# DLRM tower on one core: the last hot lot moved, layer 2 in halves around the Gram products, one-hot pieces by one instruction, three T banks

## The chip, the cores and the metric

The kernel runs on one NeuronCore of a Trainium2 chip. The metric is the device time of the whole program in microseconds (us), from one launch.

## What is computed

A batch of 2048 samples goes through the interaction part and the top network of a DLRM. 26 tables are looked up (rows of 128 floats), the dense row is put in front, all pairs of the 27 rows are multiplied, and three layers follow:

```python
e = stack([tbl_f[ids[:, f]] for f in range(26)], axis=1)
combined = concatenate([dense[:, None, :], e], axis=1)        # 2048 x 27 x 128
inter = einsum("bnd,bmd->bnm", combined, combined)[:, triu_i, triu_j]   # 351 pairs
h = concatenate([dense, inter, dense], axis=1)                # 607 columns
h = maximum(h @ W_top1 + b_top1, 0)                           # 512
h = maximum(h @ W_top2 + b_top2, 0)                           # 256
y = h @ W_top3
```

## The kernel before, in words

**Tiling.** The batch is cut into 8 steps of 256 samples, each of two sides of 128. The program is written engine by engine; semaphores order the engines, and each engine takes its instructions in the order written. There is no scheduler.

**Cold tables.** The 17 largest tables are gathered: POOL issues one indirect DMA for each table and side (L286, 34 a step, 272 in all), 128 rows of 128 floats each into `rows`. With the dense row these are 18 slots a side, in 5 groups of 4, 4, 4, 4 and 2. PE transposes one group at a time into a bank of PSUM (`transpose_group`, L322), ACT copies the bank into `featT` (`copy_cold`, L441), where the 27 vectors of each sample lie side by side, transposed. POOL gathers a group of the next step once PE has transposed the same group of this step.

**Hot tables.** The 9 smallest tables (7 of 1000 rows, 2 of 1250) stay in SBUF, split into a high and a low part (`low`, L552, in the first step). They form 5 lots, of 2, 2, 2, 1 and 2 tables. DVE makes the one-hot rows of a lot in pieces (`piece`, L568): nine pieces a step, seven of 2048 and two (lot 4) of 2560 elements a partition, in a ring of 3 buffers; each instruction compares the ids with the row numbers of one chunk. So a piece before is 4, 5 or 8 instructions. PE multiplies table chunks by the one-hot piece (`hot_lot`, L309), ACT copies the result to `featT` (L450).

**T banks.** Cold groups and hot lots share the banks `bankT0` to `bankT3`, in the order of `VISITS` (L81). PE waits until the visit before on the same bank is copied.

**Interaction and layers.** `products` (L335) makes the Gram matrices of a side by 128x2 small matmuls in groups of 32 rows (256 in the profile's rows), into the bank `gram`. Side 0's need all of side 0 and hot lot 4 in `featT`; side 1's need every group. DVE transposes `gram` (L576) and copies the triangle into `pairs` (L582); side 1's products wait for that transpose of side 0. PE transposes the pairs (L345) and runs layer 1 (L354, L356), layer 2 (L366) and layer 3 (L373) of the step *before* (`b = i - 1`) between the groups of step `i`; ACT applies bias and relu (L470, L476) and takes the result (L482).

**Order on PE in a step** (L377 to L409): T(0,0), hot 0, T(0,1), hot 1, T(0,2), pairs, hot 2, T(0,3), half of layer 1, T(0,4), T(1,0), hot 3, T(1,1), other half of layer 1, T(1,2), hot 4, layer 2, products 0, T(1,3), T(1,4), layer 3, products 1, where T(s,q) is group q of side s. Steps 0 and 1 are written out, steps 2 to 7 are a loop on PE; after it come the pairs and layers of step 7 alone.

## Time and profile before

| | us |
|---|---|
| median of 3 runs | 399.37 |
| lowest and highest | 399.32, 402.51 |
| the profiled execution | 397.04 |
| its span, first to last instruction | 395.2 |

The numbers of the trace come from the profiled execution. PE is the matmul side of TensorE and PEld its weight loads; consecutive matmuls overlap in their rows, so a row's length is more than its start-to-start distance. PEclk is the granted clock of TensorE as a share of 2.4 GHz. A wait in brackets behind a row is the idle time of the engine ahead of it, with what ended it. Steps are told by the start of T(0,0) on PE: 67.5, 115.3, 163.0, 206.6, 250.2, 293.6 and 337.1 us for steps 1 to 7.

### The profile page before, as it was taken

The numbers are of one execution on the slowest core, as the hardware profiler recorded it, in microseconds if no ns is written. First come the engines' busy times: TensorE is split into PE (matmuls) and PEld (weight loads), VectorE is DVE, ScalarE is ACT, GpSimd is POOL, SyncE is SP. The second block draws the span as 40 slices with busy tenths as digits, with TensorE's granted clock in tenths as the row PEclk, the third lists the DMA queues.
The fourth block names the chain that finished last, engine by engine and source line by source line (L and its number), as shares of the span: only waits on it lengthen the run. The fifth ranks groups of instructions, "written<-read, shape, count | busy, mean of one in ns | idle before, by whom it ended". The sixth has DMA issues, their size and how long they took to land.

```text
span 395.2 us, 13672 instructions
## 1 busy us (share of the span) xinstructions
PE 342.5 (87%) x6064; PEld 311.3 (79%) x6064; DVE 177.3 (45%) x493; ACT 165.8 (42%) x258; POOL 280.4 (71%) x280
## 2 busy tenths in 40 slices
PE   0575775999879997799989998999989998999976
PEld 0574765999669995799869996899869996999764
DVE  0789333753227531482337442581348531760110
ACT  2475413364235633155325643356235633365412
POOL 6878777777777777777777777777777777777000
PEclk9998699899889999999999999999999999999999
DMA  7999411422224322333114222333124321111000
GB/s 188 279 265 321 114 50 56 111 86 85 56 69 122 74 74 57 89 100 92 47 53 117 81 83 53 94 91 95 53 65 122 90 56 50 50 47 53 7 2 0
DMA packets 19351, 35.56 MB, mean 90 GB/s; under 512 B 6030, under 2 KB 9238, under 8 KB 19323
## 3 DMA queue, kind: packets, MB, share of 16 engines
q0 software_dynamic: 8704, 17.84, 16.7%
q1 hardware_dynamic: 10618, 17.34, 15.8%
q8 instruction: 18, 0.29, 0.3%
q14 instruction: 11, 0.08, 0.1%
HBM read 35.15 MB, written 0.01 MB: 89 GB/s over the span
## 4 chain that ended last, share of the span: by engine, by line
PE 79%; POOL 8%; issue 8%; ACT 3%; DMA 1%; DVE 0%; DVEq 0%
PE bankT L309 35%; PE gram L335 14%; PE bankH L356 10%; POOL rows L286 8%; PE bankT L322 8%; PE bankH L366 7%; PE bankH L354 4%; ACT featT L441 2%; PE bankH L345 1%; DMA rows<-in_tbl,idx 1%; PE bankH L373 1%; DMA idx<-in_cold_ids 1%; ACT featT L450 0%; DVE arena L576 0%; ACT arena L470 0%
## 5 line engine op out<-in xcount | busy, mean ns | idle before, releaser
L286 POOL DMA_INDIRECT rows<-in_tbl,idx x272 | 279.5, 1028 | 84.3 <-issue 82.6
L568 DVE TENSOR_SCALAR onehot<-ids_wide,row_no 125x512 fp32r<-125x512 int32 (+1 forms) x336 | 134.9, 468 | 85.9 <-PE bankT L309 81.2
L309 PE MATMUL bankT<-onehot,table_high 125*128 125x256 f32 x608 | 158.5, 298 | 2.0 <-issue 2.0
L309 PE MATMUL bankT<-onehot,table_low 125*128 125x256 f32 x608 | 154.6, 292 | 0.0
L309 PEld LDWEIGHTS bankT<-onehot,table_high 125*128 125x128 f32 x608 | 122.5, 201 | 2.2 <-issue 2.2
L309 PEld LDWEIGHTS bankT<-onehot,table_low 125*128 125x128 f32 x608 | 122.3, 201 | 0.0
L441 ACT COPY featT<-bankT 128x512 f32<-128x512 f32 (+1 forms) x80 | 87.5, 1143 | 76.4 <-PE bankT L322 76.4
L450 ACT COPY featT<-bankT 128x256 f32<-128x256 f32 (+1 forms) x80 | 43.8, 666 | 82.6 <-PE bankT L309 81.9
L335 PEld LDWEIGHTS gram<-featT 128*32 128x32 f32 x4096 | 45.8, 109 | 35.4 <-issue 32.6
L335 PE MATMUL gram<-featT 128*32 128x26 f32 x4096 | 54.5, 195 | 22.1 <-issue 9.9
L322 PE MATMUL bankT<-ident,rows 128*128 128x128 f32 x288 | 45.5, 287 | 23.6 <-DMA rows<-in_tbl,idx 21.4
L576 DVE STREAM_TRANSPOSE arena<-gram 128x832 f32<-128x832 f32 x16 | 16.8, 1050 | 101.6 <-PE gram L335 101.6
L322 PEld LDWEIGHTS bankT<-ident,rows 128*128 128x128 f32 x288 | 34.3, 146 | 27.0 <-issue 16.6
L356 PE MATMUL bankH<-arena,wp 128*128 128x256 f32 x192 | 46.7, 379 | 0.0
L356 PEld LDWEIGHTS bankH<-arena,wp 128*128 128x128 f32 x192 | 36.5, 190 | 5.0
L366 PE MATMUL bankH<-arena,w2s 128*128 128x256 f32 x128 | 29.2, 380 | 0.1
L470 ACT ACTIVATE arena<-bankH,b1s 128x256 f32<-128x256 f32 x32 | 13.4, 471 | 33.6 <-PE bankH L356 33.6
L366 PEld LDWEIGHTS bankH<-arena,w2s 128*128 128x128 f32 x128 | 23.7, 190 | 3.4 <-ACT arena L470 0.5
L354 PE MATMUL bankH<-denseT,wd 128*128 128x256 f32 x64 | 19.2, 381 | 0.6 <-ACT arena L464 0.6
L552 DVE TENSOR_TENSOR table_low<-arena,table_high 125x1024 fp32r<-125x1024 f32 (+1 forms) x9 | 11.3, 1284 | 11.6 <-ACT table_high L433 11.6
L476 ACT ACTIVATE arena<-bankH,b2s 128x256 f32<-128x256 f32 x16 | 6.7, 472 | 18.8 <-PE bankH L366 18.8
L582 DVE COPY pairs<-arena 128x104 f32<-128x104 f32 (+7 forms) x128 | 13.8, 188 | 1.6
(20 smaller groups left out, 64.1 us busy)
## 6 DMA issues: line engine op xcount, KB each, us to landing
ids_wide<-in_hot_ids SPq DMA_DIRECT2D x32, 256.0 KB, 3.7
rows<-in_tbl,idx POOLq DMA_INDIRECT x272, 2.7
arena<-in_tbl SPq DMA_DIRECT2D x7, 448.0 KB
arena<-in_tbl SPq DMA_DIRECT2D x2, 560.0 KB
rows<-in_dense SPq DMA_DIRECT2D x16, 64.0 KB, 2.0
ids_wide<-in_hot_ids SPq DMA_DIRECT2D x8, 128.0 KB, 3.4
wp<-in_w_pairs SPq DMA_DIRECT2D x1, 768.0 KB, 10.6
w2s<-in_w SPq DMA_DIRECT2D x1, 512.0 KB, 10.6
```

What stands on the lines that cost most here:

```text
L286: nc.gpsimd.indirect_dma_start(rows[side][:, slot, :], None, cold[slot - 1][:, :], bass.IndirectOffsetOnAxis(ap=idx[:, i * SIDES + side, s ...
L309: last = nc.tensor.matmul(o, table[h][x][0:R, c, :], onehot[n % RING][0:R, at:at + SB], start=not begun, stop=c == CH[h] - 1 and x == 1, s ...
L322: last = nc.tensor.transpose(bankT[k][:, n * P:(n + 1) * P], rows[side][:, slot, :], ident[:, :])
L335: last = nc.tensor.matmul(gram[a * S:(a + 1) * S, g, 0:N - 1], x[:, at:at + S], x[:, at + 1:at + N], start=True, stop=True)
L354: nc.tensor.matmul(o, wd[:, w], denseT[:, :], start=True, stop=False)
L356: last = nc.tensor.matmul(o, wp[:, c, w], pairsT[:, c, :], start=False, stop=c == C - 1)
L366: last = nc.tensor.matmul(hidden2_at(m), w2s[:, c, w], hid1[:, c, :], start=c == 0, stop=c == M1 - 1)
L441: nc.scalar.copy(by_sample(side)[:, :, group[0]:group[-1] + 1].rearrange("p b n -> p n b"), bankT[k][:, 0:len(group) * P].rearrange("p (n ...
L450: last = nc.scalar.copy(by_sample(side)[:, :, first:first + len(group)].rearrange("p b n -> p n b"), src[:, :, side, :])
L568: last = nc.vector.tensor_scalar(onehot[n % RING][0:R, m * width:(m + 1) * width], ids_wide[0:R, h0:h1, :].rearrange("p h b -> p (h b)"), ...
L576: nc.vector.transpose(square[:, :, :], gram[:, :, 0:N - 1].rearrange("p g j -> p j g"))\
L582: last = nc.vector.tensor_copy(pairs[side][:, at:at + (j1 - j0) * width].rearrange("p (j i) -> p j i", i=width), square[:, j0 - 1:j1 - 1, ...
```

## The change

Four edits. The last hot lot goes ahead of T(1,2). T(1,3) and T(1,4) go ahead of products 0, layer 2 is cut in two halves (by output block), one before and one behind products 0, and layer 3 goes behind products 1; in step 0, which has no layers, only the hot lot moves. `NT` is 3 instead of 4; the fourth bank holds the row numbers, now in PSUM. A one-hot piece is one `tensor_tensor` of the ids (SBUF, repeated over chunks) and the row numbers (PSUM, repeated over samples). On ACT `copy_hot(4)` and the dense copy move along.

```diff
--- before.py
+++ after.py
@@ -77,26 +77,30 @@
     PIECE = max(len(chunks) * len(LOTS[lot]) for lot, chunks in PIECES) * SB
 
 
-    NT = 4
+    NT = 3
     VISITS = [("cold", 0, 0), ("hot", 0, 0), ("cold", 0, 1), ("hot", 0, 1), ("cold", 0, 2), ("hot", 0, 2),
-              ("cold", 0, 3), ("cold", 0, 4), ("cold", 1, 0), ("hot", 0, 3), ("cold", 1, 1), ("cold", 1, 2),
-              ("hot", 0, 4), ("cold", 1, 3), ("cold", 1, 4)]
+              ("cold", 0, 3), ("cold", 0, 4), ("cold", 1, 0), ("hot", 0, 3), ("cold", 1, 1), ("hot", 0, 4),
+              ("cold", 1, 2), ("cold", 1, 3), ("cold", 1, 4)]
     assert len(VISITS) == SIDES * NG + NL
     BANK = [n % NT for n in range(len(VISITS))]
     PER_STEP = [BANK.count(k) for k in range(NT)]
     COLD_PER_STEP = [sum(BANK[n] == k for n, v in enumerate(VISITS) if v[0] == "cold") for k in range(NT)]
 
+    def visits(i):
+        return VISITS
+
     def visit(i, what, side, q):
 
-        n = VISITS.index((what, side, q))
+        n = visits(i).index((what, side, q))
         k = BANK[n]
         return k, i * PER_STEP[k] + BANK[:n].count(k)
 
     def cold_filled(i, side, q):
 
-        n = VISITS.index(("cold", side, q))
+        order = visits(i)
+        n = order.index(("cold", side, q))
         k = BANK[n]
-        return k, i * COLD_PER_STEP[k] + sum(BANK[m] == k for m in range(n + 1) if VISITS[m][0] == "cold")
+        return k, i * COLD_PER_STEP[k] + sum(BANK[m] == k for m in range(n + 1) if order[m][0] == "cold")
 
     ctx = ExitStack()
     with ctx:
@@ -117,7 +121,6 @@
         ident = sb("ident", [P, P])
         sizes = sorted(set(CH))
-        row_no = sb("row_no", [P, sum(sizes)])
...
         bankT = [pb(f"bankT{k}", [P, 512]) for k in range(NT)]
         gram = pb("gram", [P, S, S])
         bankH = [pb(f"bankH{k}", [P, 512]) for k in range(2)]
+        row_no_bank = pb("row_no", [P, sum(sizes), 1])
+        row_no = row_no_bank[:, :, :]
...
@@ -187,9 +192,10 @@
         def by_sample(side):
             return featT[side][:, 0:P * N].rearrange("p (b n) -> p b n", n=N)
 
-        def row_no_of(h, c):
-            k = sum(size for size in sizes if size < CH[h]) + c
-            return row_no[0:R, k:k + 1]
+        def row_no_of(h, chunks):
+
+            k = sum(size for size in sizes if size < CH[h])
+            return row_no[0:R, k + chunks[0]:k + chunks[-1] + 1, :]
 
         def hidden1_at(m):
             return bankH[m // 2][:, (m % 2) * SB:(m % 2 + 1) * SB]
@@ -324,7 +330,7 @@
 
             def products(i, side):
 
-                upto = VISITS.index(("hot", 0, NL - 1) if side == 0 else ("cold", 1, NG - 1))
+                upto = visits(i).index(("hot", 0, NL - 1) if side == 0 else ("cold", 1, NG - 1))
                 for k in range(NT):
                     pe.wait_ge(bankT_free[k], i * PER_STEP[k] + BANK[:upto + 1].count(k))
                 wait(pe, square_ready, i * SIDES + side)
@@ -357,15 +363,15 @@
                 if m % 2:
                     last.then_inc(hid1_full, 1)
 
-            def layer2(i):
-                for m in range(M2):
-                    w = slice(m * P, (m + 1) * P)
-                    for c in range(M1):
-                        if m == 0 and c % 2 == 0:
-                            pe.wait_ge(hid1_ready, i * 2 + (c // 2 + 1))
-                        last = nc.tensor.matmul(hidden2_at(m), w2s[:, c, w], hid1[:, c, :],
-                                                start=c == 0, stop=c == M1 - 1)
-                last.then_inc(hid2_full, 1)
+            def layer2(i, m):
+                w = slice(m * P, (m + 1) * P)
+                for c in range(M1):
+                    if m == 0 and c % 2 == 0:
+                        pe.wait_ge(hid1_ready, i * 2 + (c // 2 + 1))
+                    last = nc.tensor.matmul(hidden2_at(m), w2s[:, c, w], hid1[:, c, :],
+                                            start=c == 0, stop=c == M1 - 1)
+                if m == M2 - 1:
+                    last.then_inc(hid2_full, 1)
 
             def layer3(i):
                 pe.wait_ge(hid2_ready, i + 1)
@@ -397,16 +403,21 @@
                 if not first:
                     layer1(b, 2)
                     layer1(b, 3)
+                hot_lot(i, 4)
                 transpose_group(i, 1, 2)
-                hot_lot(i, 4)
-                if not first:
-                    layer2(b)
+                if first:
+                    products(i, 0)
+                    transpose_group(i, 1, 3)
+                    transpose_group(i, 1, 4)
+                    products(i, 1)
+                    return
+                transpose_group(i, 1, 3)
+                layer2(b, 0)
+                transpose_group(i, 1, 4)
                 products(i, 0)
-                transpose_group(i, 1, 3)
-                transpose_group(i, 1, 4)
-                if not first:
-                    layer3(b)
+                layer2(b, 1)
                 products(i, 1)
+                layer3(b)
 
             for side in range(SIDES):
                 pe.wait_ge(slack_ready, side + 1)
...
@@ -499,13 +511,13 @@
                 copy_hot(i, 3)
                 copy_cold(i, 1, 1)
                 hidden1(b, 1)
+                copy_hot(i, 4)
                 copy_cold(i, 1, 2)
-                copy_hot(i, 4)
-                hidden2(b)
                 copy_cold(i, 1, 3)
                 copy_cold(i, 1, 4)
+                copy_dense(i)
+                hidden2(b)
                 result(b)
-                copy_dense(i)
 
             for h in (0, 1):
                 high(h)
...
@@ -564,11 +576,11 @@
                     dve.wait_ge(onehot_used, (i - 1) * NP + max(m for m in range(NP) if m % RING == n % RING) + 1)
                 h0, h1 = LOTS[lot][0], LOTS[lot][-1] + 1
                 width = (h1 - h0) * SB
-                for m, c in enumerate(chunks):
-                    last = nc.vector.tensor_scalar(onehot[n % RING][0:R, m * width:(m + 1) * width],
-                                                   ids_wide[0:R, h0:h1, :].rearrange("p h b -> p (h b)"),
-                                                   row_no_of(h0, c), None, ALU.is_equal)
-                last.then_inc(onehot_ready, 1)
+                shape = [R, len(chunks), width]
+                made = onehot[n % RING][0:R, 0:len(chunks) * width].rearrange("p (c b) -> p c b", b=width)
+                given = ids_wide[0:R, h0:h1, :].rearrange("p h b -> p (h b)").unsqueeze(1).broadcast_to(shape)
+                nc.vector.tensor_tensor(made, given, row_no_of(h0, chunks).broadcast_to(shape), ALU.is_equal)\
+                  .then_inc(onehot_ready, 1)
 
             def triangle(i, side):
                 dve.wait_ge(gram_full, i * SIDES + (side + 1))
@@ -587,7 +599,7 @@
             for side in range(SIDES):
                 nc.vector.memset(featT[side][:, P * N:P * N + S], 0.0).then_inc(slack_ready, 1)
             dve.wait_ge(row_no_counted, len(sizes))
-            nc.vector.tensor_copy(row_no[:, :], row_no_int[:, :]).then_inc(row_no_ready, 1)
+            nc.vector.tensor_copy(row_no, row_no_int[:, :].unsqueeze(2)).then_inc(row_no_ready, 1)
             dve.wait_ge(row_no_ready, 1)
             made = 0
             for lot in range(NL):
```

Line numbers shift by 6 to 12: L309 becomes L315, L322 L328, L335 L341, L366 L371, L373 L379, L568 L582.

**PE, the end of a step in the loop, before.** The rows begin behind hot lot 4 (`onehot,table_low` is its last matmul; `REGISTER_ALU` rows are bookkeeping of the loop):

```order
L309 MATMUL bankT<-onehot,table_low 128x256
L366 MATMUL bankH<-arena,w2s 128x256 x8
L329 REGISTER_ALU x2
L203 REGISTER_ALU
L335 MATMUL gram<-featT 32x26 x128
L322 MATMUL bankT<-ident,rows 128x128 x6
L373 MATMUL bankH<-arena,w3s 1x256 x2
L203 REGISTER_ALU
L335 MATMUL gram<-featT 32x26 x128
L418 REGISTER_ALU
```

**The same place in the change:**

```order
L315 MATMUL bankT<-onehot,table_low 128x256
L209 REGISTER_ALU
L328 MATMUL bankT<-ident,rows 128x128 x8
L371 MATMUL bankH<-arena,w2s 128x256 x4
L328 MATMUL bankT<-ident,rows 128x128 x2
L209 REGISTER_ALU
L341 MATMUL gram<-featT 32x26 x128
L371 MATMUL bankH<-arena,w2s 128x256 x4
L335 REGISTER_ALU
L209 REGISTER_ALU
L341 MATMUL gram<-featT 32x26 x128
L379 MATMUL bankH<-arena,w3s 1x256 x2
L429 REGISTER_ALU
```

All ten transposes of T(1,2) to T(1,4) now stand between hot lot 4 and products 0, half of layer 2 stands between the two products, and layer 3 ends the step.

**DVE, the first step, before** (`table_low` is the low part of a hot table, `wd` the dense weights):

```order
L552 TENSOR_TENSOR table_low<-arena,table_high 125x1024 x2
L568 TENSOR_SCALAR onehot<-ids_wide,row_no 125x512 x8
L552 TENSOR_TENSOR table_low<-arena,table_high 125x1024
L568 TENSOR_SCALAR onehot<-ids_wide,row_no 125x256 x8
L552 TENSOR_TENSOR table_low<-arena,table_high 125x1280 x2
L568 TENSOR_SCALAR onehot<-ids_wide,row_no 125x512 x10
L601 TENSOR_TENSOR wd<-wd,arena 128x512
```

**The same place in the change:**

```order
L564 TENSOR_TENSOR table_low<-arena,table_high 125x1024 x2
L582 TENSOR_TENSOR onehot<-ids_wide,row_no 125x2048 x2
L564 TENSOR_TENSOR table_low<-arena,table_high 125x1024
L582 TENSOR_TENSOR onehot<-ids_wide,row_no 125x2048
L564 TENSOR_TENSOR table_low<-arena,table_high 125x1280 x2
L582 TENSOR_TENSOR onehot<-ids_wide,row_no 125x2560 x2
L613 TENSOR_TENSOR wd<-wd,arena 128x512
```

Nothing changes place on DVE; each piece is one longer instruction.

## Rows read from the trace of the kernel before

**Rows 1.** The page: busy time, share of the span and instructions of each engine.

```profile
PE 342.5 (87%) x6064; PEld 311.3 (79%) x6064; DVE 177.3 (45%) x493; ACT 165.8 (42%) x258; POOL 280.4 (71%) x280
```

**Rows 2.** The page: the chain that ended last, by engine.

```profile
PE 79%; POOL 8%; issue 8%; ACT 3%; DMA 1%; DVE 0%; DVEq 0%
```

**Rows 3.** Steps 1, 5: us; busy PE, PEld, DVE, ACT, POOL; PEclk, DMA share, GB/s.

```profile
67.50:115.30 47.80, 43.73 (x760) 40.01 (x759) 20.90 (x60) 19.44 (x31) 36.54 (x37) 0.93 0.28 80
...
250.20:293.60 43.40, 41.49 (x758) 37.77 (x758) 20.64 (x60) 19.39 (x31) 33.34 (x34) 1.00 0.30 81
```

**Rows 4.** Timeline of PE: the end of step 5 (hot lot 4 begins at 274.44).

```profile
274.44 0.36 PE L309 MATMUL bankT<-onehot,table_high 125*128 125x256 f32 x1
...
279.31 3.62 PE L366 MATMUL bankH<-arena,w2s 128*128 128x256 f32 x16
282.86 4.00 PE L335 MATMUL gram<-featT 128*32 128x26 f32 x256
...
287.59 1.02 PE L373 MATMUL bankH<-arena,w3s 128*1 128x256 f32 x4
289.50 3.73 PE L335 MATMUL gram<-featT 128*32 128x26 f32 x256 [0.88 <-ACT featT L441]
```

**Rows 5.** Waits: engine line waited for, us in total, times, longest.

```profile
POOL rows L286 <- issue: 82.6, 271, 0.3
...
PE gram L335 <- ACT featT L441: 7.1, 7, 1.8
```

**Rows 6.** Timeline of ACT and of DVE: the end of step 5.

```profile
287.48 1.67 ACT L441 COPY featT<-bankT 128x512 f32<-128x512 f32 x2 [3.67 <-PE bankT L322]
...
287.21 1.05 DVE L576 STREAM_TRANSPOSE arena<-gram 128x832 f32<-128x832 f32 x1 [5.92 <-PE gram L335]
```

**Rows 7.** Groups of instructions by shape: busy us, mean ns, idle before.

```profile
L568 DVE TENSOR_SCALAR onehot<-ids_wide,row_no 125x512 fp32r<-125x512 int32 x272 | 114.7, 487 | 84.7 <-PE bankT L309 80.2 <-issue 4.3
...
L576 DVE STREAM_TRANSPOSE arena<-gram 128x832 f32<-128x832 f32 x16 | 16.8, 1050 | 101.6 <-PE gram L335 101.6
...
L552 DVE TENSOR_TENSOR table_low<-arena,table_high 125x1024 fp32r<-125x1024 f32 x7 | 8.4, 1221 | 11.6 <-ACT table_high L433 11.6
...
L552 DVE TENSOR_TENSOR table_low<-arena,table_high 125x1280 fp32r<-125x1280 f32 x2 | 2.9, 1504 | 0.0
```

**Rows 8.** The gathered rows' tile: duration min/median/max in ns; landing.

```profile
L286 POOL DMA_INDIRECT rows<-in_tbl,idx x272: 940/945/2321, 3.2 to 364.3; - x136
...
DMA to landing us min/median/max: 1.7/2.7/13.3
```

**Rows 9.** Timeline of POOL: gathers 19, 35 and 239 of 272.

```profile
29.54 2.32 POOL L286 DMA_INDIRECT rows<-in_tbl,idx  x1 [0.30 <-issue]
...
52.51 1.00 POOL L286 DMA_INDIRECT rows<-in_tbl,idx  x1 [0.30 <-issue]
...
321.17 1.26 POOL L286 DMA_INDIRECT rows<-in_tbl,idx  x1 [0.30 <-issue]
```

**Rows 10.** Timeline of DVE: the first step.

```profile
26.59 3.31 DVE L568 TENSOR_SCALAR onehot<-ids_wide,row_no 125x512 fp32r<-125x512 int32 x8
29.82 1.21 DVE L552 TENSOR_TENSOR table_low<-arena,table_high 125x1024 fp32r<-125x1024 f32 x1
...
36.25 4.04 DVE L568 TENSOR_SCALAR onehot<-ids_wide,row_no 125x512 fp32r<-125x512 int32 x10
```

**Rows 11.** Timeline of PE: step 0, T(1,2) and products 0.

```profile
45.85 0.66 PE L322 MATMUL bankT<-ident,rows 128*128 128x128 f32 x4 [2.17 <-DMA rows<-in_tbl,idx]
...
54.05 2.37 PE L335 MATMUL gram<-featT 128*32 128x26 f32 x160 [1.26 <-ACT featT L450]
```

**Rows 12.** Timeline of PE: step 1, where products 0 goes on.

```profile
105.41 1.56 PE L335 MATMUL gram<-featT 128*32 128x26 f32 x93 [1.63 <-issue]
```

**Rows 13.** Timeline of PE: the end of step 7 and the tail.

```profile
374.76 2.35 PE L335 MATMUL gram<-featT 128*32 128x26 f32 x256 [0.88 <-ACT featT L441]
...
379.20 0.55 PE L345 MATMUL bankH<-ident,pairs 128*128 128x128 f32 x3 [1.57 <-DVE pairs L582]
```

More of the change, by code:

```diff
@@ L424, in _ @@
                 layer1(last, m)
-            layer2(last)
+            for m in range(M2):
+                layer2(last, m)
             layer3(last)
@@ L528, in _ @@
             copy_cold(0, 1, 1)
+            copy_hot(0, 4)
             copy_cold(0, 1, 2)
-            copy_hot(0, 4)
             copy_cold(0, 1, 3)
```

## The prediction

> **What bounds the kernel now.** I read the totals, the chain, the busy time by stretch, the waits, and then the timeline of one late step. PE is busy 87% of the span, POOL 71%, DVE 45%, ACT 42% [rows 1], and the chain that ended last is PE for 79%, POOL for 8% [rows 2]: the end is set by PE, but in the first 45 us by the gathers. A late step takes 43.4 us with PE busy 41.5 of them at the full clock; step 1 takes 47.8 at a granted clock of 0.93 [rows 3]. So a late step holds only some 2 us that are no matmul. One part of it is named: products 1 waits 0.88 us for ACT's copy of T(1,4) [rows 4], because ACT begins to copy T(1,3) and T(1,4) only at 287.48 and needs 1.67 us [rows 6]. The waits show it 7 times, 7.1 us in all [rows 5]: 1.8 in step 0, 0.88 in each of steps 2 to 7 (6 x 0.88 = 5.3). In step 1 it is a wait of 0.3 instead. POOL never waits for PE: all its 82.6 us of idle time are the 0.3 us between two gathers [rows 5].
>
> **The part on PE in steps 1 to 7.** No matmul is added or removed; 10 transposes, two halves of layer 2 and layer 3 change places. T(1,4) now stands ahead of products 0, which takes 4.00 us, and half of layer 2 (3.62 / 2 = 1.8) follows [rows 4], so ACT's copy has 5.8 us of cover in place of layer 3's 1.02 alone. The wait goes: 5.3 + 0.3 = **5.6 us gained**. What is late next? Products 1 also needs DVE's transpose of products 0. DVE began it 0.35 us behind the end of products 0 (282.86 + 4.00 = 286.86, against 287.21) and took 1.05 [rows 4, 6]: 1.4 us, under the 1.8 of the half layer, so it is hidden with 0.4 to spare. Layer 3 waits for ACT's relu of layer 2, under products 1 (3.73). Products 0 needs the copy of hot lot 4; that lot ends at 279.3, and 0.9 of transposes, 1.8 of layer and 0.2 of transposes follow it, where ACT's two copies need some 1.3.
>
> Layer 3 moves behind products 1. In steps 1 to 6 that costs and gains nothing. In step 7 PE stands still there, 1.57 us for the pairs of side 1 [rows 13], so its 0.9 us (1.02 less overlap) fall into a wait: **0.9 gained**. The result that side 1's pairs now wait for too comes 1.6 us behind products 1 (0.9, and 0.7 for ACT's copy and signals), the pairs 2.1 behind it: hidden.
>
> A cost stands against it. The products are 256 small matmuls, and PE can run out of instructions in them: in step 1 it stood 1.63 us in the midst of products 0 with "issue" as the cause [rows 12]. Products 0, straight behind a full layer 2, takes 4.00; products 1, behind a pause, 3.73 [rows 4]. Now nothing pauses ahead of products 1. From below the cost is 0; by the nearest rows it is 0.27 a step; at worst a stop like the 1.63 each time. I take 0.2 in six steps, **1.2 lost**, as the row of products 0 is the nearest; step 7 has no such loss, because there products takes 2.35 even behind the pause, with POOL done [rows 13].
>
> **Three T banks.** Each visit now waits for the third visit before it. In the late step, by the timelines of PE and ACT, the closest is T(1,1), at 270.2, on the bank of T(0,4), whose copy ends near 269.3; the next closest is T(1,4) behind the copies of hot lot 4, with about 1 us. Nothing added; the cover is ACT's idle time, and if ACT came 0.9 us later, each step would pay the excess.
>
> **The part on DVE.** A piece of 2048 elements is 4 instructions now: 8 took 3.31 us [rows 10], so 1.65 a piece. One `tensor_tensor` of 2048 is not in the trace. The nearest row is the same operation on SBUF inputs, 1221 ns for 1024 and 1504 for 1280 elements [rows 7]: 1.105 ns for each further one, so 2.35 us for 2048 and 2.9 for 2560. Read from PSUM it may cost what the transpose of `gram` does, 1050 for 832 [rows 7], 1.26 ns an element, 2.6 us; below, it could be the 1.65 of now. I take 2.35. A step's nine pieces are then 7 x 2.35 + 2 x 2.9 = 22.3 us against some 16, and with 3.8 for transposes and triangles 26 of 43. Does PE wait? The tight place is the start of a step with a ring of 3: piece 3 can begin when PE has used piece 0, 2.6 us into the step, and is wanted at 6.6; piece 5, the third from there, is wanted at 11.5. So PE waits only if a piece takes over (11.5 - 2.6) / 3 = 3.0 us. Both bounds are under it: costed at nothing.
> The Trainium skill (VectorE: DVE Perf Modes, "the perf-mode tier table") speaks against this edit: `tensor_scalar` on fp32 in SBUF runs at twice the rate of `tensor_tensor`, and a PSUM operand allows no more than the single rate. The rows agree on the direction (1.65 against 2.35); by the page's 2293 ns for 2048 elements the sum is the same, since the pieces stay hidden.
>
> **The part on POOL.** A gather is 940 ns at the least, 1028 in the mean over 272 (279.5 busy), so 24 us of POOL's time are something in its way [rows 8]. The 2.32 us gather at 29.54 lies on a `tensor_tensor` of two SBUF inputs, at 29.82 [rows 9, 10]; gathers of 1.1 to 1.3 lie on the compares. With pieces that read one operand from SBUF I take the gathers to go at 0.94 + 0.30 = 1.25 behind them. In step 0 that makes them some 3.8 us early (half of its 7 us of excess; the other half lies on the table splits, which stay).
> The Trainium skill (SBUF — State Buffer, "Who interferes with whom") says that a VectorE instruction with one SBUF input, outside the two-port modes, does not contend with GpSimd. By it POOL gets these microseconds back; where it failed, the second rival below would hold.
>
> **Step 0.** Hot lot 4 moves ahead of T(1,2), which waited 2.17 us for its rows [rows 11]. The lot can run in that wait: 2.2 gained. It also took 6.5 us there (from 46.27, when the four transposes are issued, to 54.05 - 1.26 = 52.79 [rows 11]) and takes 4.87 in a late step (274.44 to 279.31 [rows 4]); the excess is a half clock after idle time, and I take it as gained with the idle time: 1.6. Together **3.8 gained**. Below: 0, if it only waits elsewhere. Above: DVE has lot 4 ready at 36.25 + 4.04 = 40.3 [rows 10]; the longer pieces 4 to 8 make it 43.5, so hot lot 4 ends at 45.9 at the earliest, 6.9 before now. Gathers earlier by 3.8 are needed for that.
>
> **Sum.** 5.6 + 0.9 - 1.2 + 3.8 = **9.1 us**. The profiled execution is 397.04 us (395.2 of span): 387.9. The median of the runs is 2.3 higher, so 399.4 - 9.1 = **390.3 us**. A measurement of this kernel tells 1%, 4 us, from no change.
>
> **The rivals.**
> *The products eat it.* Without the pause, products 1 stops for instructions each time: 0.9 a step more than I took gives back 5 of the 9 us, 395.5. For it speaks the stop of step 1 [rows 12]; against, that products 0 shows no stop as long behind a dense layer 2. 0.14.
>
> *The gathers stay slow and become the bound.* The last gather of a step is issued 33 x 1.25 = 41.3 us after its first, lands 0.94 + 2.7 later [rows 8], and T(1,4) now comes 31.3 into a step (37.0 before). So a step must begin 13.6 us behind its first gather. Step 1: 67.5 - 52.5 = 15.0; step 7: 337.1 - 321.2 = 15.9 [rows 9]. If PE comes 7.3 early in step 7 (3.8, 0.1 and 5 x 0.68) and POOL does not, 8.6 are left of the 15.9, and 5.0 of the gain are paid back in waits for rows: 395.3. With POOL 3.8 early at step 1 and 1 us more each step it never binds. 0.08.
>
> *The pieces bind DVE: slower.* If reading repeated operands, int32 beside fp32, one of them from PSUM, takes two cycles an element, a piece is 4.4 us. A step's circle is then triangle (2.3), pieces 3 to 8 (6.5 pieces' time), second half of hot lot 4 to the end of products 1 (14.9): 17.2 + 6.5 x 4.4 = 45.8, 2.3 over now, 16 in 7 steps, and step 0 gets hot lot 4 some 12 later: about 425. It decides from 4.0 us a piece (17.2 + 26.3 = 43.5). Against: every DVE row here is at 1.3 ns or less an element. 0.05.
>
> *It does more.* The clock dips of step 1 (0.93 [rows 3]) follow idle time in and around products; denser work there, and step 0 at its upper bound, give 4 to 6 more: 385. It could be undone by half a layer 2 at half clock. 0.17.
>
> *The wait only moves*, to bank or transpose, and the change is nothing: 399. 0.04.
>
> **Numbers.** My forecast, 386.5 to 394, has 0.52. Range 384 to 398: it takes in the two rivals at 395.5 and most of the one below. Faster by over 1% (under 395.4) is the forecast, the "more" case and half of the two at 395.5: 0.80. Slower 0.06, within 1% 0.14.
>
> **What would show it.** Right: no wait of products 1 for ACT in steps 2 to 7, late steps of 42.5 to 42.9 us, `tensor_tensor` pieces of 2.3 to 2.6 us, gathers at 0.94, hot lot 4 of step 0 ending near 49. Wrong: waits of transposes for rows behind step 0, waits of PE for DVE's pieces, products 1 over 4.2 us, or a half clock that lies elsewhere.

## The result, and the profile after

The changed kernel takes **381.09 us** (median of 4 runs, 380.04 to 381.51), the kernel before beside it 400.23 (4 runs, 399.32 to 402.51): a ratio of 0.951, interval 0.946 to 0.956. The forecast was 390.3, range 384 to 398. The direction was right, the size was not: 19.1 us in place of 9.1, and the time lies below the range. Ratios and their intervals, here and below, leave out runs that lie over 1.5% above the fastest of the same kernel, medians do not, so the two need not divide out.

The two traces differ by 15.5 us (395.2 against 379.7 of span); the other 3.6 are that the profiled run of before lay 3.2 under the median of its companions (397.04 against 400.23) and that of after 0.4 above its own. The kernel before scatters: its medians in four later comparisons were 398.24 (25 runs), 398.09 (13), 398.99 (17) and 401.9 (3), with single runs from 394.4 to 405.1.

The page of the changed kernel (its trace is called `after` from here on), busy time and then the chain by engine:

```profile
PE 337.3 (89%) x6064; PEld 306.5 (81%) x6064; DVE 212.4 (56%) x229; ACT 164.3 (43%) x258; POOL 262.5 (69%) x280
PE 83%; POOL 7%; issue 6%; DMA 2%; ACT 1%; DVE 0%; DVEq 0%
```

Against [rows 1, 2], PE has lost 5 us of its own busy time without losing a matmul, DVE has gained 35, POOL has lost 18. Busy times, clock and DMA of steps 1 and 5, columns as in [rows 3]:

```profile
63.10:109.30 46.20, 41.98 (x760) 37.97 (x759) 26.47 (x31) 18.83 (x30) 34.91 (x37) 0.95 0.29 83
239.72:281.63 41.91, 41.20 (x760) 37.69 (x759) 25.10 (x28) 19.15 (x31) 31.54 (x35) 1.00 0.29 83
```

A late step is 41.9 us (43.4 before) and PE is idle in 0.7 of it (1.9 before). The timeline of PE at its end, step 5, where [rows 4] stood:

```profile
268.37 1.04 PE L328 MATMUL bankT<-ident,rows 128*128 128x128 f32 x8
269.24 1.89 PE L371 MATMUL bankH<-arena,w2s 128*128 128x256 f32 x8
270.97 0.38 PE L328 MATMUL bankT<-ident,rows 128*128 128x128 f32 x2
271.29 3.95 PE L341 MATMUL gram<-featT 128*32 128x26 f32 x256
275.16 1.99 PE L371 MATMUL bankH<-arena,w2s 128*128 128x256 f32 x8
277.09 3.76 PE L341 MATMUL gram<-featT 128*32 128x26 f32 x254
280.89 0.81 PE L379 MATMUL bankH<-arena,w3s 128*1 128x256 f32 x3
281.63 0.55 PE L328 MATMUL bankT<-ident,rows 128*128 128x128 f32 x3
```

No row has a bracket: the 0.88 of ACT is gone. So is a second wait, 0.41 us of "issue" ahead of the first transposes of each step in the loop (0.19 and 0.25 in steps 2 and 3; 2.1 us over six steps). "Issue" means that the engine waited for nothing that the profile shows. No row shown ahead of the prediction has this wait, and its text did not use it. The row in the timeline of PE in the kernel before (`before`), start of step 6:

```profile
293.64 0.54 PE L322 MATMUL bankT<-ident,rows 128*128 128x128 f32 x3 [0.41 <-issue]
```

and in its waits (engine, line and what it waited for; us in total, times, longest):

```profile
PE bankT L322 <- issue: 2.1, 6, 0.4
```

The waits of after:

```profile
POOL rows L292 <- issue: 82.6, 271, 0.3
PE bankT L328 <- DMA rows<-in_tbl,idx: 18.2, 3, 14.4
PE gram L341 <- ACT featT L453: 1.5, 1, 1.5
```

Of products 1's seven waits for ACT [rows 5] the one in step 0 is left. Groups by shape in after, columns as in [rows 7]: pieces and gathers.

```profile
L582 DVE TENSOR_TENSOR onehot<-ids_wide,row_no 125x2048 fp32r<-125x2048 int32 x56 | 125.8, 2284 | 51.8 <-PE bankT L315 51.1
L582 DVE TENSOR_TENSOR onehot<-ids_wide,row_no 125x2560 fp32r<-125x2560 int32 x16 | 44.4, 2817 | 2.2 <-PE bankT L315 2.2
L292 POOL DMA_INDIRECT rows<-in_tbl,idx x272 | 261.7, 962 | 84.3 <-issue 82.6 <-DMA idx<-in_cold_ids 1.8
```

Where the 15.5 us lie, by the start of T(0,0) in each step:

| | before | after | gained there | predicted |
|---|---|---|---|---|
| step 0 | to 67.49 | to 63.08 | 4.4 | 3.8 |
| step 1 | 47.81 | 46.20 | 1.6 | 0.1 |
| steps 2, 3 | 47.67, 43.62 | 46.37, 42.24 | 1.3, 1.4 | 0.68 each |
| steps 4, 5, 6 | 43.60, 43.45, 43.47 | 41.83, 41.91, 41.83 | 1.8, 1.5, 1.6 | 0.68 each |
| step 7, to the end of products 1 | 40.04 | 38.17 | 1.9 | 1.8 |
| tail | 18.05 | 18.07 | 0 | 0 |

So steps 1 to 6 gained 9.2 where the sum had 3.5; that is where the miss in the trace lies.

### The profile page after: what moved, and what is told of

The parts are those of the page before. It is cut to its first block, busy times and chain, and to the rows that moved or that the text cites. A ratio compares the mean times of both kernels' runs of the same rounds, so it can differ in the third digit from the quotient of the medians.

```text
span 379.7 us, 13389 instructions
## 1 busy us (share of the span) xinstructions
PE 337.3 (89%) x6064; PEld 306.5 (81%) x6064; DVE 212.4 (56%) x229; ACT 164.3 (43%) x258; POOL 262.5 (69%) x280
## 3 DMA queue, kind: packets, MB, share of 16 engines
q1 hardware_dynamic: 10618, 17.34, 15.9%
## 4 chain that ended last, share of the span: by engine, by line
PE 83%; POOL 7%; issue 6%; DMA 2%; ACT 1%; DVE 0%; DVEq 0%
PE bankT L315 35%; PE gram L341 14%; PE bankH L362 11%; PE bankT L328 8%; PE bankH L371 7%; POOL rows L292 7%; PE bankH L360 4%; PE bankH L379 2%; DMA rows<-in_tbl,idx 2%; PE bankH L351 1%; DMA idx<-in_cold_ids 1%; ACT featT L453 0%; ACT featT L462 0%; DVE arena L588 0%; ACT arena L482 0%
## 5 line engine op out<-in xcount | busy, mean ns | idle before, releaser
L292 POOL DMA_INDIRECT rows<-in_tbl,idx x272 | 261.7, 962 | 84.3 <-issue 82.6
L582 DVE TENSOR_TENSOR onehot<-ids_wide,row_no 125x2048 fp32r<-125x2048 int32 (+1 forms) x72 | 170.2, 2403 | 54.0 <-PE bankT L315 53.2
L315 PE MATMUL bankT<-onehot,table_high 125*128 125x256 f32 x608 | 155.1, 294 | 3.6 <-issue 3.6
L315 PE MATMUL bankT<-onehot,table_low 125*128 125x256 f32 x608 | 150.5, 287 | 0.0
L315 PEld LDWEIGHTS bankT<-onehot,table_high 125*128 125x128 f32 x608 | 119.0, 196 | 4.6 <-issue 4.0
L315 PEld LDWEIGHTS bankT<-onehot,table_low 125*128 125x128 f32 x608 | 119.1, 196 | 0.2
L462 ACT COPY featT<-bankT 128x256 f32<-128x256 f32 (+1 forms) x80 | 43.6, 662 | 81.5 <-PE bankT L315 80.8
L341 PE MATMUL gram<-featT 128*32 128x26 f32 x4096 | 54.2, 196 | 16.2 <-issue 10.2
L341 PEld LDWEIGHTS gram<-featT 128*32 128x32 f32 x4096 | 45.9, 111 | 26.9 <-issue 25.1
L328 PE MATMUL bankT<-ident,rows 128*128 128x128 f32 x288 | 44.3, 282 | 18.2 <-DMA rows<-in_tbl,idx 18.2
L328 PEld LDWEIGHTS bankT<-ident,rows 128*128 128x128 f32 x288 | 34.4, 145 | 23.7 <-issue 17.8
L371 PE MATMUL bankH<-arena,w2s 128*128 128x256 f32 x128 | 31.1, 386 | 0.1
L371 PEld LDWEIGHTS bankH<-arena,w2s 128*128 128x128 f32 x128 | 23.1, 190 | 3.2 <-ACT arena L482 0.5
L564 DVE TENSOR_TENSOR table_low<-arena,table_high 125x1024 fp32r<-125x1024 f32 (+1 forms) x9 | 11.4, 1289 | 10.2 <-ACT table_high L445 10.2
L494 ACT COPY y_row<-bankH 1x256 f32<-1x256 f32 x8 | 2.9, 362 | 32.2 <-PE bankH L379 32.2
## 6 DMA issues: line engine op xcount, KB each, us to landing
wp<-in_w_pairs SPq DMA_DIRECT2D x1, 768.0 KB, 12.8
w2s<-in_w SPq DMA_DIRECT2D x1, 512.0 KB, 12.8
```

The costliest lines, as they stand in the source:

```text
L292: nc.gpsimd.indirect_dma_start(rows[side][:, slot, :], None, cold[slot - 1][:, :], bass.IndirectOffsetOnAxis(ap=idx[:, i * SIDES + side, s ...
L315: last = nc.tensor.matmul(o, table[h][x][0:R, c, :], onehot[n % RING][0:R, at:at + SB], start=not begun, stop=c == CH[h] - 1 and x == 1, s ...
L328: last = nc.tensor.transpose(bankT[k][:, n * P:(n + 1) * P], rows[side][:, slot, :], ident[:, :])
L341: last = nc.tensor.matmul(gram[a * S:(a + 1) * S, g, 0:N - 1], x[:, at:at + S], x[:, at + 1:at + N], start=True, stop=True)
L371: last = nc.tensor.matmul(hidden2_at(m), w2s[:, c, w], hid1[:, c, :], start=c == 0, stop=c == M1 - 1)
L462: last = nc.scalar.copy(by_sample(side)[:, :, first:first + len(group)].rearrange("p b n -> p n b"), src[:, :, side, :])
```

## The experiments

### The order and the pieces, each alone

`e1_order4` is the kernel before with the new order alone (hot lot 4, layer 2 in halves, layer 3 last); `e2_order3` the same with three T banks.

```diff
-    NT = 4
+    NT = 3        # e2_order3 only; the order as in the change
```

> The new order on PE and ACT alone: one-hot pieces by tensor_scalar with the row numbers in SBUF, four T banks. Theory 'order': the whole gain of the late steps is the order (no wait of products 1 for ACT, and the 0.41 us at the loop's end now under layer 3): late steps of 41.8 to 42.0 us, as in the changed kernel, and a time within 3 us of its 381. Theory 'one-hot': the faster gathers leave PE something too (instruction delivery, clock): late steps of 42.5 or more and a time of 385 to 391.

> As the one before, with three T banks. If the fourth bank matters anywhere (the closest visit had about 0.9 us), late steps are longer than in the run with four; I expect them equal within 0.1 us and the times within 1 us.

`e3_onehot` has the old order, three banks and the new pieces.

> The kernel before with the new one-hot pieces (one tensor_tensor, row numbers in PSUM) and three T banks, order unchanged. Theory 'order': late steps stay at 43.4 to 43.6 us, products 1 still waits 0.88 us for ACT, and the time is within 2 us of before (400). Theory 'one-hot': 3 to 6 us faster, by gathers of 0.94 us in the first step and by a clock that stays up there.

| | median (lowest to highest, runs) | ratio to before, interval |
|---|---|---|
| e1_order4 | 395.32 (394.22 to 397.65, 10) | 0.997, 0.993 to 1.001 |
| e2_order3 | 395.77 (393.35 to 397.41, 10) | 0.995, 0.991 to 0.999 |
| e3_onehot | 394.80 (391.04 to 397.06, 10) | 0.992, 0.987 to 0.997 |

The halves bring 1 to 3 us (the order) and some 3 us (the pieces), together 17 to 19. Neither theory of the expectations had that, and it is the main finding. Three banks take no more time than four; but late steps are not equal within 0.1 us, as was expected, because the stops described next fall in other steps there. The order alone does give late steps of 41.9 us (steps 3 and 4, from one transpose of the pairs to the next), as in the changed kernel, but step 1 takes 52.3 and step 6 46.5. The timeline of PE in e1_order4: the starts of steps 1 and 6, the two places where it then stops for over 1 us, and behind the first stop six matmuls of layer 1, which take 2.77 us and elsewhere 1.46:

```profile
64.96 1.12 PE L326 MATMUL bankT<-ident,rows 128*128 128x128 f32 x4
89.14 1.12 PE L326 MATMUL bankT<-ident,rows 128*128 128x128 f32 x4 [2.75 <-DMA rows<-in_tbl,idx]
90.90 2.77 PE L360 MATMUL bankH<-arena,wp 128*128 128x256 f32 x6
289.86 0.65 PE L326 MATMUL bankT<-ident,rows 128*128 128x128 f32 x4
312.70 0.66 PE L326 MATMUL bankT<-ident,rows 128*128 128x128 f32 x4 [2.69 <-DMA rows<-in_tbl,idx]
```

This is the second rival's mechanism. It said that PE waits for rows where a step begins less than 13.6 us behind its first gather. The steps' first gathers in e1_order4 start at 54.95 (step 1), 143.56 (step 3) and 277.95 (step 6), so the distances are 10.0, 19.9 (T(0,0) of step 3 is at 163.47) and 11.9: the long stops come in the two steps under 13.6; step 5 (14.1) and step 7 (13.6) wait 0.43 and 0.24 us. In e2_order3 the distance is 10.0, 11.8 and 12.0 in steps 1, 5 and 6, with stops of 4.12, 2.32 and 2.19 us. From step 3 to 6 the gathers of a step take 44.8 us and PE's work 42.1, so 2.7 of the distance go in each step. In the changed kernel POOL needs 42.45 a step (gather 35 at 50.65, gather 239 at 305.33), and the distance at step 7 is 18.1.

Two things are not as the rival had them. The group at which PE stops for long in e1_order4 is T(1,1), and not T(1,4). And a stop costs more than its length: from T(0,0) to T(0,0) steps 1 and 6 of e1_order4 are 7.4 and 4.6 us longer than in the changed kernel, the stops are 2.75 and 2.69. Behind each stop matmuls are slow for a while (six of layer 1 take 2.77 for 1.46 us in both), and the granted clock is 0.84 from the stop of step 1 to the end of the step and 0.93 from the stop of step 6, where step 3 has 1.00. Gathers, by line, of e1_order4, to set beside the 962 ns of after:

```profile
L290 POOL DMA_INDIRECT rows<-in_tbl,idx x272 | 281.0, 1033 | 84.3 <-issue 82.0 <-DMA idx<-in_cold_ids 1.7 <-PE bankT L326 0.6
```

e3_onehot has fast gathers (961 ns) and nothing to do with them: its late steps are 43.1 to 43.5, with both waits of before. PE at the end of step 5 there:

```profile
287.20 3.84 PE L337 MATMUL gram<-featT 128*32 128x26 f32 x256 [0.77 <-ACT featT L443]
291.45 0.65 PE L324 MATMUL bankT<-ident,rows 128*128 128x128 f32 x4 [0.41 <-issue]
```

So in the kernel before PE's late step (43.5 us) was already shorter than the gathers' (44.7), and the distance fell from 21.1 at step 3 to 15.9 at step 7 without reaching the bound. The order makes PE's step 41.9 and starts step 1 earlier, so the distance is used up; the pieces make the gathers' step 42.45. Each alone meets a limit that the other removes.

### Row numbers in SBUF

`e4_rows_sbuf` is the changed kernel with the row numbers in SBUF, so that a piece reads both inputs from there.

```diff
+        row_no_sb = sb("row_no", [P, sum(sizes), 1])
-        row_no_bank = pb("row_no", [P, sum(sizes), 1])
```

> The changed kernel with the row numbers in SBUF, so that tensor_tensor reads two SBUF inputs. If the table splits slowed the gathers by their two SBUF inputs, the 72 pieces now do it too: the mean gather well over the 962 ns of the changed kernel (1100 or more, as under the splits), POOL becomes the bound and transposes wait for rows: 390 to 410 us. If the place of the row numbers does not matter, mean gather 962 and 381 us.

468.94 us (468.21 to 471.24, 4 runs), ratio 1.18, interval 1.17 to 1.19: far over the 390 to 410 expected. The piece itself is unchanged (2289 ns against 2284), but the gathers that lie beside one are not. The timeline of e4_rows_sbuf in mid-kernel, DVE and then POOL:

```profile
273.21 4.69 DVE L582 TENSOR_TENSOR onehot<-ids_wide,row_no 125x2048 fp32r<-125x2048 int32 x2 [5.51 <-PE bankT L315]
272.58 0.94 POOL L292 DMA_INDIRECT rows<-in_tbl,idx  x1 [0.30 <-issue]
273.82 2.50 POOL L292 DMA_INDIRECT rows<-in_tbl,idx  x1 [0.30 <-issue]
276.63 2.10 POOL L292 DMA_INDIRECT rows<-in_tbl,idx  x1 [0.30 <-issue]
279.03 0.94 POOL L292 DMA_INDIRECT rows<-in_tbl,idx  x1 [0.30 <-issue]
```

its gathers by line, and its waits for their rows:

```profile
L292 POOL DMA_INDIRECT rows<-in_tbl,idx x272 | 355.4, 1307 | 84.4 <-issue 82.0
```

```profile
PE bankT L328 <- DMA rows<-in_tbl,idx: 79.3, 28, 14.2
```

A gather takes 0.94 us alone and 1.9 to 3.0 where it lies on such a piece, and PE waits 28 times for rows. With the row numbers in SBUF one-instruction pieces would cost 88 us over the changed kernel, so their place in PSUM is what makes them of use, and the fourth T bank, which costs nothing to give up, makes room for it. The Trainium skill (SBUF — State Buffer, "Who interferes with whom") says that a VectorE instruction with both inputs in SBUF contends with a GpSimd instruction that reads SBUF, and that one with at most one SBUF input, outside the two-port modes, does not contend. This pair of kernels agrees, 1307 against 962 ns for the mean gather.

### Layer 3 last, and the transposes first

`e5_l3_last` is the kernel before with layer 3 behind products 1 (and ACT's dense copy ahead of layer 3's result). `e6_t_first` is the kernel before with T(1,3), T(1,4) ahead of products 0 from step 1 on.

```diff
+                products(i, 1)              # e5_l3_last
                 if not first:
                     layer3(b)
-                products(i, 1)
...
-                products(i, 0)              # e6_t_first
+                if first:
+                    products(i, 0)
                 transpose_group(i, 1, 3)
                 transpose_group(i, 1, 4)
+                if not first:
+                    products(i, 0)
```

> The kernel before with layer 3 of the step before moved behind products 1, nothing else. Products 1 still starts when ACT has copied T(1,4), so its start does not move. If the 0.41 us of idle time at the loop's end (and some of the products' slowness) lies under layer 3 there, a late step grows by 0.3 to 0.5 us over 43.5, to 43.8 to 44.0; if that idle time stays, by the whole of layer 3, to 44.4. In all 2 to 4 us slower, or 5 to 7.

> The kernel before with T(1,3) and T(1,4) ahead of products 0 in steps 1 to 7, nothing else: layer 2 whole ahead of them, layer 3 between the products. Theory: the wait for ACT (0.95 us a late step) goes and the 0.41 us at the loop's end stay: late steps of 42.5 us, some 6 us faster in all. Rival: products 1 gains from no pause ahead of it at all: 41.9, as in the changed kernel.

e5_l3_last: 401.25 us (400.26 to 402.49, 4 runs), ratio 1.010 (1.006 to 1.014), late steps 43.6 to 43.9. e6_t_first: 396.72 (393.30 to 399.29, 10 runs), ratio 0.995 (0.991 to 0.999), late steps 43.1 to 43.4, one 44.7 with a wait of 1.04 us for rows in it, at a distance of 12.8: some 1.5 us gained by the medians, where 6 or more were expected. PE at the end of step 5, first e5_l3_last:

```profile
293.17 4.04 PE L335 MATMUL gram<-featT 128*32 128x26 f32 x254 [1.86 <-ACT featT L441]
297.24 0.81 PE L373 MATMUL bankH<-arena,w3s 128*1 128x256 f32 x3
297.98 0.66 PE L322 MATMUL bankT<-ident,rows 128*128 128x128 f32 x4
```

then e6_t_first:

```profile
287.27 4.10 PE L335 MATMUL gram<-featT 128*32 128x26 f32 x256 [0.95 <-DVE arena L579]
291.79 0.65 PE L322 MATMUL bankT<-ident,rows 128*128 128x128 f32 x4 [0.41 <-issue]
```

With layer 3 last, the 0.41 at the turn of the loop is gone, though the wait of products 1 for ACT grew by 0.98, since layer 3 no longer covers it. With layer 3 in its old place the 0.41 stays, in e6_t_first as in e3_onehot. And without half a layer 2 between the products the wait for ACT only turns into one for DVE's transpose of products 0, 0.95: the prediction's "1.4 us, under the 1.8 of the half layer" is the cover that this kernel lacks, since it has 1.0 of layer 3 there and no more. The expectation of 42.5 or 41.9 us a step had not carried that over to this kernel.

### Step 0

`e7_hot_behind` is the changed kernel with hot lot 4 behind T(1,2) again. `e11_step0` is the changed kernel with T(1,3) ahead of products 0 in step 0.

```diff
-                hot_lot(i, 4)               # e7_hot_behind; VISITS and ACT's copies alike
                 transpose_group(i, 1, 2)
+                hot_lot(i, 4)
...
-                    products(i, 0)          # e11_step0
                     transpose_group(i, 1, 3)
+                    products(i, 0)
```

> The changed kernel with hot lot 4 behind T(1,2) again, in every step. If the first step's 4.4 us came from running the lot in T(1,2)'s wait for rows and from the clock that stays up, step 1 begins 3 to 4.5 us later than at 63.1, with late steps unchanged (41.9): 384 to 385.5 us. If the earlier gathers alone brought it, within 1 us of 381.

> The changed kernel with T(1,3) ahead of products 0 in step 0 too. Products 1 of step 0 waits 1.54 us for ACT's copies of T(1,3) and T(1,4); with one of the two copied under products 0, I expect 0.8 to 1.1 us off: step 1 begins near 62.1 instead of 63.1. If T(1,3) waits for its rows there instead (its last gather is issued at 45.7, products 0 begins at 49.3), nothing, or slower.

e7_hot_behind: 384.21 us (380.74 to 389.46, 4 runs), ratio 0.963 (0.956 to 0.970), late steps 41.8 to 42.1. The time is within the 384 to 385.5 expected, but its interval touches that of the changed kernel. T(1,2) waits 2.75 us for its rows again; products 0 of step 0 in the timeline of PE, e7_hot_behind:

```profile
51.12 2.38 PE L341 MATMUL gram<-featT 128*32 128x26 f32 x160 [1.26 <-ACT featT L462]
```

and in `after`:

```profile
49.32 2.37 PE L341 MATMUL gram<-featT 128*32 128x26 f32 x160 [0.91 <-ACT featT L462]
```

In these two traces the lot's place is worth 1.8 us at products 0, 1.1 at the start of step 1 (64.17 against 63.08) and 2.3 at its pairs: less than the 3 to 4.5 expected. But two traces can't settle it. Several kernels share one step 0, and their starts of step 1 differ by up to 2.7 us:

| step 0 has | start of step 1, us |
|---|---|
| old place, old pieces (before, e5_l3_last, e6_t_first) | 67.49, 68.63, 68.92 |
| new place, old pieces (e1_order4, e2_order3) | 64.96, 64.34 |
| old place, new pieces (e3_onehot, e7_hot_behind) | 66.90, 64.17 |
| both (after, e8_woven) | 63.08, 62.79 |

By the means of these rows the place is worth 3.7 us with the old pieces and 2.6 with the new, the pieces 2.8 and 1.7. Both edits gain in step 0; how the 4.4 us divide between them is known to a microsecond or two only.

e11_step0: 379.75 us (377.83 to 383.50, 6 runs), ratio 0.952 (0.946 to 0.958). Step 1 begins at 61.49, 1.6 earlier, its pairs 0.8 earlier. Products 1 of step 0 no longer waits 1.54 us for ACT; T(1,3) waits 1.22 us for rows and products 1 waits 0.95 for DVE instead. It is 1.3 us under the changed kernel's 381.09, and the intervals of the two ratios overlap: not told apart.

### What the products cost

`e8_woven` is the changed kernel with the matmuls of each half of layer 2 put in among the small ones: two behind each of the first four lots of 48 small matmuls in products 0, and of 32 in products 1 (as the profile counts them).

```diff
+                    if work and g and g % (6 if side == 0 else 4) == 0:
+                        work.pop(0)()       # a quarter of the half layer
```

> The changed kernel with the two halves of layer 2 woven into the products: one of its four matmuls behind each sixth group of four in products 0, behind each fourth in products 1. A late step spends 3.9 and 3.6 us on two products that take 2.25 in the last step, where POOL is done. Theory 'delivery': instructions of the small matmuls arrive too slowly while gathers run, and long matmuls between them let the supply catch up: half layer and product together take 4.2 to 5 us instead of 5.6, late steps of 39.5 to 41 us, 8 to 15 us faster than the changed kernel. Theory 'pace': the small matmuls themselves are slower beside gathers: no change over 0.3 us a step.

392.42 us (391.33 to 393.36, 4 runs), ratio 0.989 (0.985 to 0.993): 11 us slower than the changed kernel, where a gain was expected. PE in step 4, the end of products 0 and the beginning of products 1:

```profile
232.20 0.70 PE L374 MATMUL bankH<-arena,w2s 128*128 128x256 f32 x2
232.83 0.79 PE L344 MATMUL gram<-featT 128*32 128x26 f32 x64
234.77 0.45 PE L344 MATMUL gram<-featT 128*32 128x26 f32 x32 [1.15 <-DVE arena L599]
```

Products 0 with its half layer takes 5.5 us (5.6 apart), products 1 with its own 5.7 (5.5): weaving gains nothing on PE, and it takes away the half layer that had covered DVE's transpose. Seven waits for that transpose, 8.4 us, six of T(1,4) for ACT, 3.0 us, and one of T(1,4) for rows in step 1, 1.08 us, more than cover the 9.8 us between the two traces.

`e9_no_gather` is the changed kernel and `e12_order_no_gather` is e1_order4, each with the gathers of step 0 alone; later steps use those rows again.

```diff
-                            if slot:
+                            if slot and i == 0:
```

> The changed kernel with the gathers of step 0 only (the cold rows of step 0 serve all steps, so steps 1 to 7 compute on the wrong rows). No engine waited for a gather in the late steps, so what goes is the gathers' company alone. If they slow the delivery or the pace of the small matmuls, both products take about 2.3 us in every late step, as in step 7 with the gathers done: late steps of 38.5 us, some 20 us faster than the changed kernel. If step 7 was fast for another reason, late steps stay at 41.9.

> The new order alone (tensor_scalar pieces, row numbers in SBUF, four T banks) with the gathers of step 0 only, so that steps 1 to 7 compute on the wrong rows. If the one-hot instruction matters to PE only through the speed of the gathers, this is as fast as the changed kernel without gathers (365.3 us, late steps of 38.9), within 2 us, and the stall of step 1 that the order alone showed (52.3 us) is gone. If the form of the pieces gives PE something else, it stays several us above.

365.34 us (2 runs, ratio 0.915) for e9_no_gather, 16 under the changed kernel where some 20 were expected, and 367.70 (2 runs, ratio 0.915, against a before of 401.9) for e12_order_no_gather. That is 2.4 us more, where 2 were allowed; in the traces step 1 begins 4.1 us later, and the difference is made in step 0, in which both still gather. Late steps are 38.9 us in both, with the new pieces and with the old, and the stop of step 1 for rows is gone. PE in a late step of e9_no_gather:

```profile
260.64 2.35 PE L337 MATMUL gram<-featT 128*32 128x26 f32 x256
264.85 2.32 PE L337 MATMUL gram<-featT 128*32 128x26 f32 x254
```

So of a late step's 41.9 us, 3.0 are the company of the gathers in the products (3.95 and 3.76 against 2.35 and 2.32), and in late steps the form of the pieces does nothing to PE itself: it acts through the gathers alone. The stops of products 0 and 1 for "issue" in steps 1 and 2 stay without gathers (2.27 and 1.88 us in step 1 of e9_no_gather), so those have another cause, which no run here shows.

### Slower pieces

`e10_slow_pieces` is the changed kernel with the first half of each piece made twice, so that a piece of 2048 elements takes 3.5 us (1.21 and 2.29); the wait makes DVE end the first half before it begins the whole.

```diff
+                nc.vector.tensor_tensor(made[:, 0:half, :], given[:, 0:half, :], ...)
+                dve.wait_ge(half_made, i * NP + n + 1)
```

> The changed kernel with the first half of each one-hot piece made twice: a piece of 2048 elements takes 1.2 + 2.3 = 3.5 us on DVE instead of 2.3, and the result is the same. By the prediction's sum PE waits from 3.0 us on: piece 5 ready 2.6 + 3 x 3.5 = 13.1 us into a step and wanted at 11.5, so 1.6 us a step more, late steps of 43.5; with step 0 some 15 us slower than the changed kernel, 393 to 400. If DVE has more room than that, late steps stay at 41.9 and only step 0 grows.

401.61 us (398.26 to 405.18, 10 runs), ratio 1.005 (1.000 to 1.009): over the 393 to 400 expected. Late steps are 43.4 to 44.0 us, as reckoned; step 1 begins 8.0 us later than in the changed kernel, not 15. PE now waits once a step for a piece, here in step 5:

```profile
269.47 0.39 PE L316 MATMUL bankT<-onehot,table_high 125*128 125x256 f32 x1 [1.27 <-DVE onehot L588]
```

The reckoning for DVE (PE waits from 3.0 us a piece) gave a wait of 1.6 us a step at 3.5, and 1.27 came; late steps grew by some 1.9, so 0.6 of that has another cause. By that reckoning pieces of 2.28 us leave room for 0.7 more.

## Why the prediction missed

The sum was 10.0 us short: 5.7 in steps 1 to 6, 0.7 in steps 0 and 7, and 3.6 between profiled runs and medians.

**The wait of products 1 (5.6).** Right for steps 2 to 7: the 5.3 us went, by ACT's earlier copies, with the half layer as cover for DVE. e6_t_first shows that both are needed. The 0.3 us of step 1 was put down to ACT too, but its row says 0.33 "issue"; a stop of 0.38 for "issue" stands in products 1 of the changed kernel's step 1 as well.

**Layer 3 in steps 1 to 6, "costs and gains nothing".** This is the step that failed: a term put at nothing without a reason, though a wait stood where layer 3 goes. With layer 3 there the 0.41 us at the turn of the loop is gone; e5_l3_last shows that alone. The row was in the timeline and in the waits of before (2.1 us, six times), and the prediction does not mention it. **2.1 us** missed.

**Products 1 slower, 1.2 lost.** Wrong as well. It did not come: 3.76 for 254 matmuls where 3.73 stood for 256, and products 0 3.95 where 4.00 stood. The term was read from step 5 alone, where products 1 behind its pause was the faster. In steps 3 and 4 of the kernel before products 1 took 4.09 us behind the same pause, and products 0 of step 3 took 3.79. So the pause was not what made products 1 the faster; **1.2 us** missed. e9_no_gather shows what makes the products slow: the gathers beside them.

**The rest of steps 1 to 6.** 9.2 - 3.5 = 5.7 missed, 3.3 are named above, 2.4 are left. In step 5 that rest is small (1.54 = 0.88 + 0.41 + 0.25); the largest part, 1.1, lies in step 1, where the prediction had 0.1 and 1.6 came. The stops for "issue" in step 1's products are still there (1.35, 0.38 and 2.33 us, where 1.63, 0.33 and 1.65 stood), so they did not bring it. The start of the step did: from T(0,0) to the pairs PE took 10.5 us before and 9.0 after, at a granted clock (third figure from the end) of 0.84 against 1.00, the first row from `before`, the second from `after`:

```profile
67.50:78.00 10.50, 10.50 (x78) 10.50 (x77) 7.59 (x22) 3.70 (x5) 8.08 (x8) 0.84 0.41 110
63.10:72.10 9.00, 9.00 (x78) 9.00 (x78) 8.27 (x12) 3.79 (x5) 6.83 (x8) 1.00 0.40 119
```

That this is the work of the change is not shown: the same stretch took 9.0 us in e6_t_first, whose step 0 is that of the kernel before, and 10.2 in e7_hot_behind.

**Layer 3 under the wait of step 7 (0.9).** With the 0.88 of ACT it made 1.8 in step 7; 1.9 came.

**Step 0 (3.8).** 4.4 came. Hot lot 4 ended near 48 (near 49 forecast) and took 4.9 us, not 6.5. But the prediction gave all of it to the lot's place, and the pieces with their faster gathers bring a part too (the table of step 0 above); that the size was met is in part luck. The gathers came 1.9 us early (gather 35 at 50.65), not 3.8.

**Three banks, pieces, gathers.** Right: e2_order3 costs nothing against e1_order4; pieces took 2.28 and 2.82 us (2.35 and 2.9 forecast), gathers 0.94. What the prediction did not see is how much these gathers were needed. It priced the second rival at 5 us and 0.08 as a danger *of* the change; it is the state of the order without the pieces, and costs 14 there (395.3 against 381.1). Step 1's distance in the changed kernel is 12.4 us (63.08 - 50.65), under 13.6, and there was no wait for rows. The rival's bound was too high: it added 0.94 to the 2.7 of landing, but rows land some 2.5 us behind the start of their gather (in e8_woven, at the same distance, T(1,4) of step 1 waits until 94.03 for a gather begun at 91.53). That makes the bound 12.4 to 12.5 for gathers at 1.25, and the changed kernel stands on it: T(1,4) of step 1 begins at 94.33, its last gather at 91.83. In later steps there is more room (20.1 at step 3), but it falls again, as the gathers need 42.45 a step and PE 41.9.

**The sum against the median.** The profiled run plus 2.3 was taken for both kernels. Against the medians of the result the profiled run of `before` was 3.2 low and that of `after` 0.4 high, so 3.6 us of the 10 missed are scatter between runs; against the medians of 398 to 399 the gain is 17 to 18 us. Why the kernels scatter is open. It is not shown that the change takes the scatter away: its four runs lie within 1.5 us, but e11_step0 spans 5.7 us and e7_hot_behind 8.7.

**The rivals.** *The gathers bind*: above; not in the change, but in the order without the pieces. *The products eat it*: fell, with no stop added in the late steps. *The pieces bind DVE*: fell, at 2.28 us a piece (its argument, 1.3 ns or less an element in every row, overlooked the compares of 256 elements at 386 ns, 1.5 an element). *It does more* (385, 0.17) was the nearest, but for the most part by another mechanism than its clock dips: these account for 1.5 us at the start of step 1, and the turn of the loop and the 1.2 that was not lost for 3.3. *The wait only moves*: true of e6_t_first, not of the change.

## What to carry to other kernels

List every wait of the step that is short and repeated, those marked "issue" at a loop's turn too, and ask of each moved piece of work whether it covers one. Before shortening the bounding engine's step, write down the period of each engine that feeds it, and the lead that it has: here PE's step was 43.5 us, the order takes 1.5 off it, and the gathers took 44.7, so the lead of 15 to 21 us shrinks by nearly 3 us a step. In such a case a slower VectorE instruction that leaves GpSimd's gathers alone can pay. Read a small term from every step and not from one. When two edits bring little each, read where each stops before dropping either.

## What the runs showed of the hardware

- A gather beside a `tensor_tensor` with both inputs in SBUF takes 1.9 to 3.0 us in place of 0.94; with one input in PSUM 0.94; in the kernel before, with `tensor_scalar` compares, three in ten of the gathers of steps 1 to 6 take 1.0 to 1.28 and one 2.07 (e4_rows_sbuf, after, before).
- 256 small matmuls (128x32 by 26) take 3.5 to 4.1 us in late steps while gathers run and 2.3 without (before, after, e9_no_gather). Whether it is their instructions or their data that come late is not settled; two wide matmuls every 48 small ones did not win it back.
- The 0.41 us at a loop's turn on TensorE is gone when 0.8 us of layer 3's matmuls (256 columns) end the body (after, e5_l3_last), and stays when the small ones do (before, e3_onehot, e6_t_first).
- Behind a stop of TensorE of 2.7 us for rows, six matmuls take 2.77 us in place of 1.46, at a granted clock of 0.84 and 0.93 for the rest of the step (e1_order4, steps 1 and 6).
